# The second tile's state decay behind the mix's low halves, the ffn's relu ahead of the convolution's high halves

## The edit

On VectorE the decay of the state leaves `gate_heads` and becomes a function of its own. In the first tile it is called just ahead of `gate_heads`; in the second tile (of the first half only, as before) it is called after both `mix_low` calls. On ScalarE the relu of ffn_k leaves `front_ffn` and is called ahead of `front_conv_high`, which makes the convolution's two high halves. No instruction is added or left out.

```diff
-                bank, emptied = filled(kind, b, ("ffn_k", r, 0))
-                nc.scalar.activation(flat(kact[:]), bank, ACT.Relu).then_inc(emptied, 1)
                 bank, emptied = filled(kind, b, ("ffn_r", r, 0))
                 nc.scalar.activation(ffn[:].rearrange("p c d -> p (c d)"), bank, ACT.Tanh,
                                      scale=0.5).then_inc(emptied, 1)
+
+            def front_relu(kind, b, r):
+
+                bank, emptied = filled(kind, b, ("ffn_k", r, 0))
+                nc.scalar.activation(flat(kact[:]), bank, ACT.Relu).then_inc(emptied, 1)
...
                     gt_copy(kind, b, h, 0)
                     if front:
+                        front_relu(kind, b, h + 1)
                         front_conv_high(n + 1)
                         front_ffn(kind, b, h + 1, n + 1)
...
             front_conv("first", 0, 0, 0)
+            front_relu("first", 0, 0)
             front_conv_high(0)
...
-                if not (h == 1 and c == 1):
-
-                    nc.vector.tensor_tensor(state[:], state[:], carry[:].unsqueeze(2).to_broadcast([T, PAIRS, HW]),
-                                            ALU.mult).then_inc(state_decayed, 1)
...
+            def decay_state(b, h, c):
+
+                dve.wait_ge(num_filled, tile_of(b, h, c) + 1)
+                nc.vector.tensor_tensor(state[:], state[:], carry[:].unsqueeze(2).to_broadcast([T, PAIRS, HW]),
+                                        ALU.mult).then_inc(state_decayed, 1)
...
+                        if c == 0:
+                            decay_state(b, h, 0)
                         gate_heads(b, h, c)
                         if c == 1:
                             if front:
                                 mix_low(n + 1, 0)
                                 mix_low(n + 1, 1)
+                            if h == 0:
+                                decay_state(b, 0, 1)
                             gate_skip(b, h, 1)
```

## The program it belongs to

```python
xn = _layernorm(x)                                     # outer norm
# RWKV part
xk = mu_k * xn + (1.0 - mu_k) * x_prev                 # the "mix"; x_prev is xn one token earlier
xr = mu_r * xn + (1.0 - mu_r) * x_prev
k_act = square(relu(xk @ W_k.T))                       # "ffn_k", the relu of the change
ffn = sigmoid(xr @ W_r.T) * (k_act @ W_v.T)            # "ffn_r", "ffn_v"
# mLSTM part
x_t = layernorm(xn) @ W_up_l.T + b_up_l
x_c = silu(causal_conv_over_features(x_t))             # 4 taps, the "convolution"
q, k = x_c @ W_q.T + b_q, (x_c @ W_k.T + b_k) / 8      # 8 heads of 64
v, o = x_t @ W_v.T + b_v, sigmoid(x_t @ W_o.T + b_o)
def step((c, n, m), token):                            # over the 512 tokens
    c = fe * c + ie * outer(v, k)                      # "state"; fe is the decay
    n = fe * n + ie * k
    ...
    return c @ q / maximum(n . q, 1)                   # numerators over the denominator
out = (layernorm_per_head(o * h) + x_c @ W_skip.T) * silu(r) 
return x + out @ W_down.T + b_down + ffn
```

## The kernel as it stood

| what | value |
|---|---|
| median of 3 runs | 1651.72 us (1651.47 to 1652.25) |
| the profiled execution's own time | 1652.64 us |
| span of the profiled execution | 1650.9 us |
| mean granted TensorE clock | 0.993 |
| busy: TensorE matmul / weight load | 98% / 88% |
| busy: VectorE / ScalarE / GpSimd | 74% / 46% / 62% |
| chain that ended last: TensorE / VectorE | 89% / 5% |

### One profiled run, no edit

How to read it: one execution, slowest core, us unless ns; L and a number is a source line. 1 busy time by engine, 2 the same in 40 slices (tenths; PEclk the granted TensorE clock), 3 DMA queues, 4 the chain that set the end, 5 groups by cost and what they waited for, 6 DMA issues and landing times.

```text
span 1650.9 us, 37020 instructions
## 1 busy us (share of the span) xinstructions
PE 1610.0 (98%) x12792; PEld 1459.7 (88%) x12792; DVE 1215.9 (74%) x2833; ACT 762.8 (46%) x1793; POOL 1023.5 (62%) x1506
## 2 busy tenths in 40 slices
PE   7999999999999999999999999999999999999996
PEld 5788999988999998999998999998899998898995
DVE  4587777787777787777777777787777778777774
ACT  3444455444445444445444444544445544444541
POOL 6265656675656676566666665666565667565665
PEclk9999999999999999999999999999999999999998
DMA  7011111111111101111101111101111110111110
GB/s 240 27 31 49 45 51 51 30 30 48 47 49 51 43 18 51 48 45 51 51 15 46 48 45 51 51 23 38 48 45 51 51 34 27 48 51 45 52 39 15
DMA packets 112395, 77.60 MB, mean 47 GB/s; under 512 B 7904, under 2 KB 108640, under 8 KB 112368
## 3 DMA queue, kind: packets, MB, share of 16 engines
q1 hardware_dynamic: 109392, 76.99, 16.7%
q10 hardware_dynamic: 2976, 0.27, 0.1%
HBM read 68.33 MB, written 8.91 MB: 47 GB/s over the span
## 4 chain that ended last, share of the span: by engine, by line
PE 89%; DVE 5%; issue 1%; POOL 1%; ACT 0%; POOLq 0%; DVEq 0%; ACTq 0%
PE ring L749 15%; PE ring L750 13%; PE ring L751 13%; PE ring L827 9%; PE ring L828 9%; PE ring L829 9%; PE num_ps L875 5%; PE sc_ps L843 4%; PE num_ps L865 3%; PE ring L852 2%; PE ring L896 2%; PE ring L743 2%; DVE mixed L1333 2%; PE sc_ps L885 1%; PE ring L798 1%
## 5 line engine op out<-in xcount | busy, mean ns | idle before, releaser
L1118 ACT ACTIVATE dec<-dec,cols_aw 128x128 f32<-128x128 f32 x512 | 156.7, 392 | 78.2 <-DMA dec<-row_scratch 75.7
L1201 POOL TENSOR_TENSOR sr<-sr,mhg_all 128x512 f32<-128x512 f32 x64 | 88.5, 1383 | 156.6 <-DVE sk L1450 156.6
L1195 POOL TENSOR_SCALAR_AFFINE_SELECT dec<-dec 128x1024 f32<-128x1024 f32 x64 | 70.6, 1102 | 162.1 <-ACT dec L1118 160.5
L749 PE MATMUL ring<-xc_hi,wk_hi 128*128 128x256 f32 x512 | 147.2, 288 | 0.0
L751 PE MATMUL ring<-xc_hi,wq_lo 128*128 128x256 f32 x512 | 145.0, 283 | 0.0
L749 PE MATMUL ring<-xc_hi,wq_hi 128*128 128x256 f32 x512 | 144.9, 283 | 0.0
L750 PE MATMUL ring<-xc_lo,wq_hi 128*128 128x256 f32 x512 | 144.9, 283 | 0.0
L750 PE MATMUL ring<-xc_lo,wk_hi 128*128 128x256 f32 x512 | 144.9, 283 | 0.0
L751 PE MATMUL ring<-xc_hi,wk_lo 128*128 128x256 f32 x512 | 144.7, 283 | 0.0
L1126 ACT ACTIVATE k_w<-sr 128x512 f32<-128x512 f32 x64 | 39.9, 623 | 219.4 <-DVE sr L1435 219.4
L1187 POOL TENSOR_TENSOR base<-base,xa 128x512 f32<-128x512 f32 x32 | 41.6, 1300 | 152.3 <-DVE xa L1415 152.3
(11 more groups left out here) (246 smaller groups left out, 5583.9 us busy)
## 6 DMA issues: line engine op xcount, KB each, us to landing
dec<-row_scratch SPq DMA_DIRECT2D x128, 256.0 KB, 4.3
g_all<-row_scratch SPq DMA_DIRECT2D x64, 256.0 KB, 4.0
xin<-in_L_attn_x_dram SPq DMA_DIRECT2D x32, 256.0 KB, 2.6
out_dram<-base SPq DMA_DIRECT2D x64, 128.0 KB, 1.8
stage<-in_L_attn_W_q_dram SPq DMA_DIRECT2D x1, 1024.0 KB, 7.6
stage<-in_L_attn_W_k_dram SPq DMA_DIRECT2D x1, 1024.0 KB, 10.2
stage<-in_L_attn_W_v_dram SPq DMA_DIRECT2D x1, 1024.0 KB, 6.4
stage<-in_L_attn_W_o_dram SPq DMA_DIRECT2D x1, 1024.0 KB, 8.6
```

Source lines behind the costliest of these rows:

```text
L749: pe.matmul(dst, w[0], act[0], start=first, stop=False, skip_group_check=True)
L1118: ins = nc.scalar.activation(dec[c][:, j, i, :], dec[c][:, j, i, :], ACT.Exp, scale=-1.0, bias=cols_aw[:, c, hd:hd + 1])
L1195: nc.gpsimd.affine_select(out=d, in_=d, compare_op=ALU.is_ge, fill=0.0, base=0, pattern=[[0, H], [1, T]], channel_multiplier=-1).then_inc( ...
L1201: nc.gpsimd.tensor_tensor(sr[c][:], sr[c][:], mhg_all[:], ALU.mult).then_inc(gain_ready, 1)
```

## Forecast, written ahead of the run

TensorE was taken to bound the kernel; 8.5 us saved ahead of ffn_k and 7.7 us ahead of down summed to 16.2 us off 1651.7, about 1635.5 us. Expected was 1636 us, between 1632 and 1643.

## On the chip

Change in run time: -1.3%.

The changed kernel took 1630.03 us (median of 4 runs, 1629.39 to 1630.45) against 1651.99 us of the kernel before beside it: 0.9865 of it, with a 95% interval from 0.9854 to 0.9877, or 21.96 us less. The range given, 1632 to 1643 us, does not hold it; the gain was larger than forecast.

What follows compares the result with a forecast made beforehand.

Steps and rivals of the forecast that it cites:

- TensorE bounds, and both moves take away one gap each: TensorE, on 89% of the chain that ended last, has two short recurring gaps, ahead of ffn_k and down; each move removes one.
- 0.53 us, 16 times, ahead of ffn_k: First half of each sequence: spacing from the convolution's last matmul to ffn_k shrinks from 0.75 to 0.22 us, saving 8.5 us.
- The count of what a wait costs: At ffn_k and down, each gap was counted between matmul starts: 0.53 us 16 times and 0.25 us 31 times.
- 0.25 us, 31 times, ahead of down: Down waits for the relu to free ffn_k's bank; with the relu earlier, 0.25 us goes 31 times, 7.7 us.
- The decay stands directly in the chain ahead of the low halves; put behind them, it ends the gap: On VectorE, the 1.11 us decay precedes the mix's low halves; behind both, the first ends well before TensorE finishes the convolution.
- The convolution's high halves lose little behind the relu, and the gates' matmuls do not come to wait for them: ScalarE idled 0.39 us before the high halves, so they lose little; gates' matmuls waiting 0.2 us could mean some 1658 us.

## Looking back

### Why the prediction was right on the cause and too small in size

The kernel became 21.96 us faster (1651.99 to 1630.03 us), where 16.2 us were forecast, because two short waits of TensorE, the engine that sets the pace, went away. The larger part, 11.7 us by the trace, is the wait ahead of ffn_k (the product that the relu reads) in the 16 first halves of a sequence: VectorE's low half of the mix, one of its inputs, came late, because the state's decay in front of it took 1.11 us where it needs 0.42 us, held up beside GpSimd's add into base (a sum of input and bias for the output). The other 9.9 us is the wait in 31 halves ahead of down (the block's last product), which fills the PSUM bank of ffn_k and so needs the relu to have read it.

- *TensorE bounds, and both moves take away one gap each*: right. With the decay moved alone the kernel took 1641.7 us and kept the wait ahead of down 31 times; with the relu moved alone it took 1642.62 us and kept the wait ahead of ffn_k 16 times.
- *0.53 us, 16 times, ahead of ffn_k: the 0.75 us between the convolution's last start and ffn_k's should shrink to the 0.22 us of a sequence's second half*: too small. The 0.22 us was taken for what TensorE needs there. It is a small wait itself: in the second half too the low half of the mix was late, 0.98 us long beside the same add. In the first half the spacing fell to 0.12 us, so 0.63 us went; and with GpSimd's adds put off it was 0.12 us in both halves.
- *The count of what a wait costs*: this is the main step that was mis-sized, in both terms. It ended at the first matmul behind the wait. The second one was late again: 0.22 us behind the first at ffn_k and 0.19 us at down, against 0.12 and 0.11 us after the change. That is 0.10 us 16 times and 0.08 us 31 times, 4.1 us; with the 1.6 us of the point above, and 0.24 in place of 0.25 us ahead of down, the 16.2 us forecast become 21.6 us.
- *0.25 us, 31 times, ahead of down*: right between the starts, where the trace gives 0.24 us.
- *The decay stands directly in the chain ahead of the low halves; put behind them, it ends the gap*: right, but the only reason given was its place. With the decay moved just behind the gate products (VectorE's products of the output gate and the numerators), still ahead of both low halves, the kernel took 1640.85 us, no more than with the decay behind them. With the decay left in its place and GpSimd's adds put off, the longest decay fell from 1.12 to 0.43 us. What mattered is what ran beside it.
- *The convolution's high halves lose little behind the relu, and the gates' matmuls do not come to wait for them*: right. They began 0.60 us behind the start of the relu ahead of them, with no idle time of ScalarE in between, and the gates' matmuls show no wait that they did not have before.

The Trainium skill's page "SBUF — State Buffer", section "Who interferes with whom", says that VectorE and GpSimd share a pair of SBUF ports, that a VectorE instruction with two SBUF inputs contends with a GpSimd instruction that reads SBUF, and that one with at most one SBUF input (outside the 2-port perf modes) does not. By that rule the decay and the low halves are exposed and the gate products are not; the traces agree: 1.11 us against 0.42 us for the decay beside the add and away from it, 0.41 to 0.42 us for every one of the 128 gate products of the kernel before, where 15 of their 64 pairs ran beside that add, and after, where 31 did.

### What to carry to other kernels

Where one engine sets the pace, look at the spacing of its successive starts, not at its busy share: at 98% busy, two gaps of less than a microsecond, 16 and 31 times, held 1.3% of the time, and the cost of such a gap includes the late second matmul behind it. When an instruction's longest time is well over its median, see what runs on the neighbouring engine at that moment before blaming its place; another order of the same work may be all that is needed. Moving the neighbour instead can be worse: with GpSimd's adds put off, the collision only moved to a longer chain and cost 19 us.

### What the runs showed of the hardware

A VectorE instruction with both inputs in SBUF was stretched beside a GpSimd add: the decay from 0.42 to 1.11 us, a low half from 0.68 to 0.98 us, the pair of silu products from 1.63 to 2.46 us. An instruction that reads PSUM and one tile of SBUF kept its 0.41 us. It is not a one-sided matter: where they met the silu, GpSimd's adds took 1.52 and 1.62 us instead of 1.28 and 1.30 us (GpSimd's spans are rough).

In the kernel before, behind these waits of TensorE the second 256-column matmul started 0.19 to 0.23 us after the first instead of 0.11 to 0.12 us, 31 times at ffn_k (16 first halves, 15 second halves) and 31 times at down. The lag goes with how late the first one's weight load started. With the load 0.11 to 0.24 us ahead of its matmul, as in the kernel after, the 16 places at ffn_k and the 31 at down show none. In the first halves at ffn_k the second matmul came mostly 0.15 to 0.17 us behind with the load some 0.07 us ahead (GpSimd's adds put off), 0.20 us with 0.03 us (decay behind the gate products) and 0.22 us with 0.00 to 0.01 us (kernel before). In the first two of these the first matmul itself was on time, 0.12 us behind the convolution, so a late first matmul is not needed for the lag.
